# Windowed attention on one core: statistics of image 2 spread over eight pairs, the last pair and y handled by rows, wo moved in memory, waits of the tensor engine rearranged

## The chip, the core and the metric

The kernel runs on one core of one Trainium2 chip. The core has a tensor engine (PE, with its weight loads shown apart as PEld), a vector engine (DVE), a scalar engine (ACT), a GpSimd engine (POOL) and a queue engine (SP) that issues all data transfers here. Every engine works through its own instructions in order and waits on semaphores that the others raise. The metric is the device time of one execution in microseconds; before the change its median is 1995.39 us over 3 runs (1991.81 to 1995.92).

## What is computed

The input x has the shape (2, 128, 256, 256): two images, 128 rows each, 256 positions per row, 256 channels, in float32. Cut to what matters, the reference is:

```
g = group_norm(x)                 # 32 groups of 8 channels; mean and variance over a whole image
qkv = g @ w_in.T + b_in           # 256 -> 768; every image row is a sequence of 256 positions
scores = q @ k.T / sqrt(64)       # 4 heads of 64; only |i - j| <= 16 is kept
out = softmax(scores) @ v
y = out @ w_out.T + b_out
result = x + y
```

The group statistics of an image have to be known before its first projection, and each of the two images has its own.

## The kernel before

Two image rows are handled together: a *pair* is 512 positions, and there are 128 pairs, 64 for each image. Both matrices and activations are split into a high and a low part of the type fp32r, so that each projection product is three matmuls (`three`, line 484).

**One pair on the tensor engine** (`step`, line 602). For pair t it runs the projection of v(t) (12 matmuls of 512 columns), the scores of t, the product of the probabilities of t-1 with v (`weigh_v`, line 555, called PV below), the projections of q and k of t+1 (24 matmuls of 512 columns), and the output projection of t-1 (`project_out`, line 576, 24 matmuls of 256 columns, whose moving operands are `wo_hi` and `wo_lo`). This is a loop of 64 turns of two pairs. In the last turn q and k of a pair 128 that doesn't exist are computed too, and after the loop PV and the output projection of pair 127 are left.

**One pair on the vector engine** (`step`, line 1003). It turns v(t), adds the mask to the scores, finds the peaks, makes the low part of the attention output of t-1 (`o_low`), turns x of t+3, takes a share of the statistics of image 2, divides the exponentials of the first row (`divide_exps(t, 0)`), takes a second share, does a piece of the closing sums (`gather`), adds y of t-1 to x (`keep_y`, line 940, one instruction for both rows), and divides the second row.

**The statistics of image 2** are taken while image 1 is computed. Image 2 comes in 16 chunks (`nat_x`), each in two halves of channels, 16 instructions `bn_stats` to a half. `nat_units` (line 322) says which pair takes what: pairs 0 to 3 a whole chunk each, 32 instructions; pairs 4 to 51 a quarter of a chunk each, 8 instructions. From pair 52 on `gather` (line 793) closes the sums, a step a pair, up to the scaled weights in pair 60; their high and low parts for image 2 are made in pairs 62 and 63.

**The other engines.** ACT copies k, q and the high part of the attention output out of PSUM and takes the exponentials, which it writes to PSUM (`exps`). POOL splits x(t+2) (`split_x`) and adds the bias to the residual (`residual`). SP loads x, the residual and the chunks of statistics, swaps halves of q and k, and stores the result of a pair (`store`, line 411). After its last pair POOL raises `x_wrapped` once more (line 768), which the tensor engine's projection of pair 128 waits for.

Of the kernel before, what the change touches and what calls it, by code (L numbers as in the profile page):

```python
# [13 lines left out]
P = 128  # L14
# [6 lines left out]
KB = 64  # L21
# [51 lines left out]
def banded_attention(nc, x, w_in_t, w_out_t, b_in_c, b_out_r, mask_d, unit_d, average_d, spread_d, out):  # L73
# [44 lines left out]
    with ExitStack() as ctx:  # L118
# [49 lines left out]
        sb("half", [P, LINE])  # L168
# [94 lines left out]
        y_kept = sem("y_kept")  # L263
        y_out = [sem(f"y_out{i}") for i in range(2)]
# [14 lines left out]
        UNUSED = 1  # L279

# [41 lines left out]
        def nat_units(t, b):  # L322

            if b == 1 or t.turn is None and t.fixed >= SUMS:
                return []
            if t.turn is None and t.fixed < EARLY:
                return [(t.fixed, k, (0, 1)) for k in range(KH)]
            n = (t - EARLY).fixed
            return [((t - EARLY).over(LATER) + EARLY, n // 2 % KH, (n % 2,))]

        @block.sync
        def _(sp):
# [78 lines left out]
            def store(pair):  # L411
                sp.wait_ge(y_kept, (pair + NONE_Y).counts())
# [15 lines left out]
            store(Pair(PAIRS - 1))  # L428
            for at in range(2):
                sp.wait_ge(y_out[at], 16 * (PAIRS // 2))  # L430

        @block.tensor
        def _(pe):
# [61 lines left out]
            def project_q(pair):  # L495
                weights_split(pair, 1)
                pe.wait_ge(x_wrapped, pair.counts())
                if at_step(pair, 0):
                    pe.wait_ge(stat_taken, 4 * CHUNKS)
                else:  # L500

                    pe.wait_ge(v_turned, (pair - 1 + NONE_V).counts())
# [52 lines left out]
            def weigh_v(pair):  # L555
                pe.wait_ge(p_turned, pair.counts(2) + NONE_P)
                pe.wait_ge(v_turned, (pair + NONE_V).counts())

                pe.wait_ge(olo_made, (pair - 1 + NONE_O).counts())
# [4 lines left out]
                for m in list(range(0, HB + 1, 2)) + list(range(1, HB, 2)):  # L564
                    first, end = max(m - 1, 0), min(m + 1, HB)
                    for s in range(TOGETHER):
# [9 lines left out]
            def project_out(pair):  # L576
                pe.wait_ge(olo_made, (pair + NONE_O).counts())
                for u in range(2):
# [12 lines left out]
                last.then_inc(y_done, 1)  # L591
# [9 lines left out]

            def step(t):
                project_v(t)
                scores(t)
                weigh_v(t - 1)
# [8 lines left out]
            weigh_v(Pair(PAIRS - 1))  # L614
            project_out(Pair(PAIRS - 1))

        @block.scalar
        def _(act):
# [33 lines left out]
            def exponent(pair, s):  # L652

                act.wait_ge(peak_found, pair.counts())
# [13 lines left out]
            def o_high(pair):  # L668
                act.wait_ge(o_done, (pair + UNUSED).counts())
                act.wait_ge(y_done, (pair - 1 + UNUSED).counts())  # L670
                act.activation(oT[:, 0].rearrange("p k (s q) -> p (k s) q", q=SEQ), ps_o[:, :, 0:SEQ],  # L671
                               ACT.Identity).then_inc(ohi_made, 1)

# [20 lines left out]
            def step(t, b):  # L694

                if at_step(t, HALF - 1):
                    act.wait_ge(v_done, HALF)
                    split_w(1, 2)
                if exists(t + 2):
# [20 lines left out]

            act.sem_inc(q_kept, KH)
            o_high(Pair(PAIRS - 1))

        @block.gpsimd
        def _(pool):
# [35 lines left out]
            def step(t, b):  # L761
                if exists(t + 2):
                    split_x(t + 2)
                residual(t)

            main(pool, step)

            pool.sem_inc(x_wrapped, 1)  # L768

        @block.vector  # L770
        def _(dve):
# [148 lines left out]

            def find_peaks(pair):
# [17 lines left out]

            def keep_y(pair):  # L940
                dve.wait_ge(res_made, pair.counts())
                dve.wait_ge(y_done, (pair + UNUSED).counts())
                y = res[:, pair.slot(2)].rearrange("p t c -> p (t c)")
                dve.tensor_tensor(y, ring[:, bank_set(pair.slot(2))].rearrange("p s c -> p (s c)"), y, ALU.add  # L944
                                  ).then_inc(y_kept, 1)

            def divide_exps(pair, s):
# [4 lines left out]
                dve.tensor_reduce(sums, exps[:, banks], AX_X, ALU.add).then_inc(total_made, 1)  # L952
# [103 lines left out]
```

## Time and profile before

| | us |
|---|---|
| median of 3 runs | 1995.39 |
| profiled execution, its own time | 1996.36 |
| its span, first to last instruction | 1994.6 |
| PE busy | 1947.4 |
| DVE busy | 1671.6 |
| ACT busy | 1077.1 |
| POOL busy | 775.2 |

A row of the timeline gives the start, the time until the end of the last of a run of like instructions, the engine, the line, the operation with output and input, the count, and in brackets the idle time ahead of it with what ended it. Matmuls overlap, so the start of the next group says more than the modelled end of one.

### The profile page before, as it was taken

Reading aid. Unit: us, or ns where it says so; the run is one execution under the profiler, and the core shown is the slowest. Engines: PE = TensorE matmul, PEld = TensorE weight load, DVE = VectorE, ACT = ScalarE, POOL = GpSimd, SP = SyncE. Lnnn points to the kernel's source line nnn. Section 1 sums busy time; section 2 is a strip of 40 time slices with the busy share of each in tenths; the row PEclk is TensorE's granted clock in tenths of the full one; section 3 lists DMA queues with packets and bytes.
Section 4 is the critical chain, followed back from the end, with each engine's and each line's share of the span. In section 5 each row is a group of like instructions: output and inputs, shape, how many; then the busy total and the mean of one; then the engine's idle time right before and its main releaser. Section 6 shows DMA issues by size and latency. Waiting matters only on the chain.

```text
span 1994.6 us, 100450 instructions
## 1 busy us (share of the span) xinstructions
PE 1947.4 (98%) x43220; PEld 1678.3 (84%) x43220; DVE 1671.6 (84%) x2502; ACT 1077.1 (54%) x2836; POOL 775.2 (39%) x514
## 2 busy tenths in 40 slices
PE   7888999999999999999999999999999999999998
PEld 7767888888888888888888888888888888888887
DVE  8979898989898998988888877878787878778775
ACT  0044555565656565555656565555656565655553
POOL 0033443444444444434344443434344444444340
PEclk9989999999999999999999999999999999999999
DMA  9968666667666766655554555555555555555542
GB/s 391 354 172 246 180 183 191 186 170 199 181 188 170 197 181 181 179 151 148 141 157 133 156 140 153 146 148 152 139 160 139 156 138 156 139 155 144 150 128 86
DMA packets 551720, 342.19 MB, mean 172 GB/s; under 512 B 284304, under 2 KB 547344, under 8 KB 547600
## 3 DMA queue, kind: packets, MB, share of 16 engines
q1 hardware_dynamic: 551696, 341.93, 61.6%
q8 instruction: 8, 0.13, 0.0%
q14 instruction: 16, 0.13, 0.0%
HBM read 203.43 MB, written 67.11 MB: 136 GB/s over the span
## 4 chain that ended last, share of the span: by engine, by line
PE 90%; DVE 4%; DMA 3%; issue 2%; ACT 1%; SPq 0%; POOL 0%; DVEq 0%; ACTq 0%; POOLq 0%
PE ring L435 78%; PE ps_o L435 11%; DMA stat_x<-in_x 3%; PE ring L446 1%; DVE nat_moments L780 1%; DVE res L944 0%; DVE prob L957 0%; DVE x_turn L911 0%; DVE total L952 0%; DVE probT L962 0%; DVE moments L773 0%; DVE oT L936 0%; ACT ps_o L664 0%; DMA res<-in_x 0%; DMA out<-res 0%
## 5 line engine op out<-in xcount | busy, mean ns | idle before, releaser
L435 PE MATMUL ring<-xT,w_hi 128*128 128x512 f32 x3088 | 980.5, 399 | 3.0 <-POOLq L768 2.2
L435 PEld LDWEIGHTS ring<-xT,w_hi 128*128 128x128 f32 x3088 | 563.1, 189 | 126.0 <-POOLq L768 2.4
L664 ACT ACTIVATE ps_o<-score,peak 128x64 f32<-128x64 f32 x2048 | 508.9, 306 | 190.5 <-DVE oT L936 184.8
L435 PE MATMUL ring<-xT,w_lo 128*128 128x512 f32 x1544 | 608.5, 394 | 0.0
L671 ACT ACTIVATE oT<-ps_o 128x1024 fp32r<-128x1024 f32 x128 | 131.5, 1027 | 612.4 <-PE ps_o L435 612.4
L729 POOL TENSOR_TENSOR res<-res,b_out 128x1024 f32<-128x1024 f32 x128 | 308.4, 2410 | 372.2 <-DMA res<-in_x 372.2
L742 POOL CAST xT<-x_turn 128x1024 fp32r<-128x1024 f32 x127 | 132.1, 1040 | 685.4 <-PE ring L435 672.2
L435 PE MATMUL ring<-wo_hi,oT 128*128 128x256 f32 x2064 | 386.6, 280 | 2.4 <-DVE oT L936 2.4
L435 PEld LDWEIGHTS ring<-xT,w_lo 128*128 128x128 f32 x1544 | 290.7, 188 | 67.0
L435 PEld LDWEIGHTS ring<-wo_hi,oT 128*128 128x128 f32 x2064 | 325.3, 189 | 8.1 <-DVE oT L936 2.6
L944 DVE TENSOR_TENSOR res<-ring,res 128x1024 f32<-128x1024 f32 x128 | 156.7, 1224 | 180.9 <-PE ring L435 180.6
L744 POOL TENSOR_TENSOR xT<-x_turn,xT 128x1024 fp32r<-128x1024 f32 x127 | 303.4, 2389 | 10.2
L435 PE MATMUL ring<-wo_lo,oT 128*128 128x256 f32 x1032 | 288.6, 280 | 0.0
L952 DVE TENSOR_REDUCE total<-ps_o 128x8 f32<-128x512 f32 x256 | 174.8, 683 | 82.7 <-ACT ps_o L664 82.7
L435 PE MATMUL ps_o<-probT,v_sb 32*64 32x64 f32 (+1 forms) x18576 | 226.6, 234 | 12.2 <-issue 7.2
L435 PEld LDWEIGHTS ps_o<-probT,v_sb 32*64 32x64 f32 x18576 | 208.8, 131 | 24.5 <-issue 13.1
L435 PEld LDWEIGHTS ring<-k_swap,q_swap 64*32 64x32 f32 x8192 | 160.5, 105 | 52.1 <-issue 52.1
L634 ACT ACTIVATE x_turn<-x_turn,neg_mean 128x1024 f32<-128x1024 f32 x128 | 147.2, 1150 | 94.6 <-DVE neg_mean L870 90.8
L435 PEld LDWEIGHTS ring<-wo_lo,oT 128*128 128x128 f32 x1032 | 193.8, 188 | 5.3
L962 DVE STREAM_TRANSPOSE probT<-prob 128x512 f32<-128x512 f32 x256 | 182.1, 711 | 8.7
L435 PE MATMUL ring<-k_swap,q_swap 64*32 64x64 f32 x8192 | 181.1, 225 | 5.4 <-issue 4.3
L435 PE MATMUL ring<-k_sb,q_sb 64*32 64x64 f32 x8192 | 186.3, 226 | 0.0
(85 smaller groups left out, 1893.4 us busy)
## 6 DMA issues: line engine op xcount, KB each, us to landing
xr<-in_x SPq DMA_DIRECT2D x512, 128.0 KB, 3.2
res<-in_x SPq DMA_DIRECT2D x128, 512.0 KB, 4.0
out<-res SPq DMA_DIRECT2D x128, 512.0 KB, 3.4
k_swap<-k_sb SPq DMA_DIRECT2D x256, 144.0 KB, 2.4
stat_x<-in_x SPq DMA_DIRECT2D x32, 1024.0 KB, 7.3
nat_x<-in_x SPq DMA_DIRECT2D x32, 1024.0 KB, 6.1
q_swap<-q_sb SPq DMA_DIRECT2D x256, 128.0 KB, 2.3
w_in<-in_w_in_t SPq DMA_DIRECT2D x1, 768.0 KB, 8.3
```

The costliest lines, as they stand in the source:

```text
L435: return pe.matmul(o, l, r, start=start, stop=stop)
L446: last = pe.transpose(ring[:, bank, P * j:P * (j + 1)], stat_x[:, n, 4 * u + j].rearrange("p (l k) -> p k l", k=KH)[:, k], unit[:])
L634: act.activation(x_turn[:], x_turn[:], ACT.Identity, bias=neg_mean[b][:, 0:1]).then_inc(x_centred, 1)
L664: last = act.activation(exps[:, n // BB, n % BB], score[:, n], ACT.Exp, bias=peak[:, n:n + 1], scale=-1.0)
L671: act.activation(oT[:, 0].rearrange("p k (s q) -> p (k s) q", q=SEQ), ps_o[:, :, 0:SEQ], ACT.Identity).then_inc(ohi_made, 1)
L729: pool.tensor_tensor(res[:, at], res[:, at], b_out[:].unsqueeze(1).broadcast_to([P, TT, C]), ALU.add).then_inc(res_made, 1)
L742: pool.tensor_copy(xT[:, h, 0, :, HALO:HALO + RING], x_turn[:]).then_inc(xhi_made, 1)
L744: pool.tensor_tensor(xT[:, h, 1, :, HALO:HALO + RING], x_turn[:], xT[:, h, 0, :, HALO:HALO + RING].bitcast(F32), ALU.subtract).then_inc(xl ...
L780: last = dve.bn_stats(nat_moments[:, HG * k + g, bass.ds(chunk, 1)] .rearrange("p a e s -> p (a e s)"), nat_x[:, k, :, GS * g:GS * (g + 1)])
L944: dve.tensor_tensor(y, ring[:, bank_set(pair.slot(2))].rearrange("p s c -> p (s c)"), y, ALU.add).then_inc(y_kept, 1)
L952: dve.tensor_reduce(sums, exps[:, banks], AX_X, ALU.add).then_inc(total_made, 1)
L962: dve.transpose(probT[:, cols], prob[:, cols]).then_inc(p_turned, 1)
```

## The change

- `EARLY` is 8: pairs 0 to 7 take half a chunk each, 16 instructions, where pairs 0 to 3 took 32 and pairs 4 to 7 took 8. The quarters follow from pair 8 to pair 55. The closing sums begin at pair 56; two pieces fall on pair 56, two on pair 57, and the end of the variance and the scaling of the weights both on pair 61.
- `keep_y` is two instructions, one a row, each waiting for its row of the output projection, which now signals twice.
- `wo_hi` and `wo_lo` move by 384 bytes in each partition: from 320 to 192 modulo 512. What lies behind them moves along.
- On the tensor engine PV waits for one semaphore in place of three, with its value computed at the start of the step; the scores no longer wait for k, which the projection of v already waits for, but for the x of the next pair, which the projection of q waited for.
- The last pair has its own steps: mask, peaks, exponentials (written to SBUF), PV, output projection, y and the store go by rows, ACT and POOL raise the counts that pair 128 asks for earlier, and the last store is two.

```
-    EARLY = 4
+    EARLY = 8
+    EARLY_CHUNKS = EARLY // KH
-    LOOP0, LOOP0_END = EARLY, EARLY + LATER * (NATS - EARLY)
+    LOOP0, LOOP0_END = EARLY, EARLY + LATER * (NATS - EARLY_CHUNKS)
-    MEANS_SUMMED, LEVEL, SQUARE, LANES, TURN, MEET, SPREAD, SCALE = (SUMS + n for n in range(1, 9))
+    MEANS_SUMMED, LEVEL, SQUARE, LANES, TURN, MEET, SPREAD, SCALE = (SUMS + n for n in (0, 1, 1, 2, 3, 4, 5, 5))
...
-        sb("half", [P, LINE])
+        sb("apart", [P, 7 * LINE])
         wo_hi = sb("wo_hi", [P, TOGETHER, KH, C], F32R)
...
-                return [(t.fixed, k, (0, 1)) for k in range(KH)]
+                return [(t.fixed // KH, t.fixed % KH, (0, 1))]
...
             def scores(pair):
-                pe.wait_ge(k_kept, pair.counts(KH))
                 pe.wait_ge(swapped, pair.counts(SWAPS * 16))
-                pe.wait_ge(y_kept, (pair - 2 + NONE_Y).counts())
+                pe.wait_ge(y_kept, (pair - 2 + NONE_Y).counts(TOGETHER))
+                pe.wait_ge(x_wrapped, (pair + 1).counts())
...
-            def weigh_v(pair):
-                pe.wait_ge(p_turned, pair.counts(2) + NONE_P)
-                pe.wait_ge(v_turned, (pair + NONE_V).counts())
-                pe.wait_ge(olo_made, (pair - 1 + NONE_O).counts())
+            def weigh_v(pair, turned, rows=(0, 1)):
+                pe.wait_ge(p_turned, turned)
...
-            weigh_v(Pair(PAIRS - 1))
-            project_out(Pair(PAIRS - 1))
+            for s in range(TOGETHER):
+                weigh_v(Pair(LAST), 2 * LAST + s + 1 + NONE_P, (s,))
+            for s in range(TOGETHER):
+                project_out(Pair(LAST), (s,))
...
+                if at_step(t, LAST):
+                    act.wait_ge(q_kept, PAIRS * KH)
+                    act.sem_inc(q_kept, KH)
+                    exponent(t, 0)
+                    o_high(t - 1)
+                    exponent(t, 1)
+                    return
...
+                if at_step(t, LAST - 1):
+                    pool.wait_ge(x_wrapped, PAIRS)
+                    pool.sem_inc(x_wrapped, 1)
                 residual(t)
             main(pool, step)
-            pool.sem_inc(x_wrapped, 1)
...
+            def keep_y_row(pair, s):
+                dve.wait_ge(res_made, pair.counts())
+                dve.wait_ge(y_done, (pair + UNUSED).over(1) * TOGETHER + s + 1)
+                y = res[:, pair.slot(2), TT // 2 * s:TT // 2 * (s + 1)].rearrange("p t c -> p (t c)")
+                dve.tensor_tensor(y, ring[:, KH * pair.slot(2) + s], y, ALU.add).then_inc(y_kept, 1)
...
+            def last_step(t):
+                turn_v(t)
+                mask_and_peak_by_rows(t)
+                divide_exps(t, 0)
+                o_low(t - 1)
+                divide_exps(t, 1)
+                keep_y(t - 1)
+                for s in range(TOGETHER):
+                    o_low_row(t, s)
+                for s in range(TOGETHER):
+                    keep_y_row(t, s)
```

The vector engine in pair 1 of the kernel before, from the share of statistics to the second row of the softmax:

```order
L780 BN_STATS nat_moments<-nat_x 128x6 [waits nat_in0]
L780 BN_STATS nat_moments<-nat_x 128x6 x15
L952 TENSOR_REDUCE total<-ps_o 128x8 [waits exp_done]
L954 RECIPROCAL total<-total 128x8 [waits total_made]
L957 TENSOR_TENSOR prob<-ps_o,total 128x512 [waits total_inverted]
L962 STREAM_TRANSPOSE probT<-prob 128x512 [waits o_done,p_made]
L780 BN_STATS nat_moments<-nat_x 128x6 [waits nat_in1]
L780 BN_STATS nat_moments<-nat_x 128x6 x15
L944 TENSOR_TENSOR res<-ring,res 128x1024 [waits y_done,res_made]
L952 TENSOR_REDUCE total<-ps_o 128x8 [waits exp_done]
```

The same place of the vector engine in the changed kernel:

```order
L822 BN_STATS nat_moments<-nat_x 128x6 [waits nat_in1]
L822 BN_STATS nat_moments<-nat_x 128x6 x15
L1021 TENSOR_REDUCE total<-ps_o 128x8 [waits exp_done]
L1023 RECIPROCAL total<-total 128x8 [waits total_made]
L1025 TENSOR_TENSOR prob<-ps_o,total 128x512 [waits total_inverted]
L1030 STREAM_TRANSPOSE probT<-prob 128x512 [waits o_done,p_made]
L1007 TENSOR_TENSOR res<-ring,res 128x512 [waits y_done,res_made] x2
L1021 TENSOR_REDUCE total<-ps_o 128x8 [waits exp_done]
```

The second group of 16 `bn_stats` ahead of `keep_y` (the row that writes `res`) is gone, and `keep_y` is two instructions of 512.

The tensor engine in its loop before, from the last group of scores (`ring<-k_sb,q_sb`) over PV (`ps_o<-probT,v_sb`) to the projection of q (`ring<-xT,w_hi`):

```order
L435 MATMUL ring<-k_sb,q_sb 32x64 x4
L435 MATMUL ps_o<-probT,v_sb 64x32 [waits olo_made,p_turned,v_turned]
L435 MATMUL ps_o<-probT,v_sb 64x32 x7
L435 MATMUL ps_o<-probT,v_sb 64x64 x24
L435 MATMUL ps_o<-probT,v_sb 64x32 x8
L435 MATMUL ps_o<-probT,v_sb 64x64 x32
L497 REGISTER_ALU
L435 MATMUL ring<-xT,w_hi 128x512 [waits v_turned,x_wrapped]
```

The same place of the tensor engine in the changed kernel:

```order
L444 MATMUL ring<-k_sb,q_sb 32x64 x4
L444 MATMUL ps_o<-probT,v_sb 64x32 [waits p_turned]
L444 MATMUL ps_o<-probT,v_sb 64x32 x7
L444 MATMUL ps_o<-probT,v_sb 64x64 x24
L444 MATMUL ps_o<-probT,v_sb 64x32 x8
L444 MATMUL ps_o<-probT,v_sb 64x64 x32
L444 MATMUL ring<-xT,w_hi 128x512 [waits v_turned]
```

Two waits are gone at PV, one wait and one register instruction behind it. (A row here stands for two matmuls of the trace, since a plain float32 matmul runs in two passes.) The wait on `x_wrapped` stands ahead of the scores now.

The end of the vector engine's program before, from the low part of pair 126 on (`oT`):

```order
L936 TENSOR_TENSOR oT<-ps_o,oT 128x1024 [waits ohi_made]
L952 TENSOR_REDUCE total<-ps_o 128x8 [waits exp_done]
L954 RECIPROCAL total<-total 128x8 [waits total_made]
L957 TENSOR_TENSOR prob<-ps_o,total 128x512 [waits total_inverted]
L962 STREAM_TRANSPOSE probT<-prob 128x512 [waits o_done,p_made]
L952 TENSOR_REDUCE total<-ps_o 128x8 [waits exp_done]
L954 RECIPROCAL total<-total 128x8 [waits total_made]
L957 TENSOR_TENSOR prob<-ps_o,total 128x512 [waits total_inverted]
L962 STREAM_TRANSPOSE probT<-prob 128x512 [waits o_done,p_made]
L944 TENSOR_TENSOR res<-ring,res 128x1024 [waits y_done,res_made]
L936 TENSOR_TENSOR oT<-ps_o,oT 128x1024 [waits ohi_made]
L944 TENSOR_TENSOR res<-ring,res 128x1024 [waits y_done,res_made]
```

The end of the vector engine's program in the changed kernel, from the softmax of the first row of pair 127 to the last y:

```order
L1030 STREAM_TRANSPOSE probT<-prob 128x512 [waits o_done,p_made]
L991 TENSOR_TENSOR oT<-ps_o,oT 128x1024 [waits ohi_made]
L1021 TENSOR_REDUCE total<-prob 128x8 [waits exp_done]
L1023 RECIPROCAL total<-total 128x8 [waits total_made]
L1025 TENSOR_TENSOR prob<-prob,total 128x512 [waits total_inverted]
L1030 STREAM_TRANSPOSE probT<-prob 128x512 [waits o_done,p_made]
L1007 TENSOR_TENSOR res<-ring,res 128x512 [waits y_done,res_made] x2
L999 TENSOR_TENSOR oT<-ps_o,oT 128x256 [waits ohi_made]
L999 TENSOR_TENSOR oT<-ps_o,oT 128x256
L999 TENSOR_TENSOR oT<-ps_o,oT 128x256 [waits ohi_made]
L999 TENSOR_TENSOR oT<-ps_o,oT 128x256
L1007 TENSOR_TENSOR res<-ring,res 128x512 [waits y_done,res_made] x2
```

The low part of pair 126 stands behind the first row's softmax of pair 127 now, where it stood ahead of it, and the low part and y of pair 127 are in pieces of a row.

## Rows read from the trace of the kernel before

**Rows 1.** The page: busy time, share of the span, and count by engine.
```profile
PE 1947.4 (98%) x43220; PEld 1678.3 (84%) x43220; DVE 1671.6 (84%) x2502; ACT 1077.1 (54%) x2836; POOL 775.2 (39%) x514
```
**Rows 2.** Timeline of PE, one pair: start, length, group, idle ahead.
```profile
1013.04 0.26 PE L435 MATMUL ring<-k_swap,q_swap 64*32 64x64 f32 x4
...
1016.12 0.74 PE L435 MATMUL ring<-xT,w_hi 128*128 128x512 f32 x2
...
1021.77 0.28 PE L435 MATMUL ring<-wo_hi,oT 128*128 128x256 f32 x1
...
1024.59 0.63 PE L435 MATMUL ring<-xT,w_hi 128*128 128x512 f32 x2
...
1027.46 0.26 PE L435 MATMUL ring<-k_swap,q_swap 64*32 64x64 f32 x4
```
**Rows 3.** Stretches: length, busy (count) of PE, PEld, DVE, ACT, POOL; clock, DMA.
```profile
1500.00:1644.20 144.20, 144.20 (x3323) 124.32 (x3322) 114.82 (x140) 83.07 (x222) 60.86 (x40) 1.00 0.56 148
1985.30:1988.60 3.30, 3.22 (x15) 3.22 (x16) 0.03 (x1) 0.00 (x0) 0.00 (x0) 0.50 0.03 7
```
**Rows 4.** Groups by line and shape: busy us, mean ns, idle ahead.
```profile
L435 PE MATMUL ring<-wo_hi,oT 128*128 128x256 f32 x2064 | 386.6, 280 | 2.4 <-DVE oT L936 2.4
L957 DVE TENSOR_TENSOR prob<-ps_o,total 128x512 f32<-128x512 f32 x256 | 177.0, 691 | 8.8
L944 DVE TENSOR_TENSOR res<-ring,res 128x1024 f32<-128x1024 f32 x128 | 156.7, 1224 | 180.9 <-PE ring L435 180.6
L435 PE MATMUL ps_o<-probT,v_sb 32*64 32x32 f32 x4128 | 103.5, 226 | 9.6 <-DVE probT L962 5.0 <-issue 4.6
L808 DVE TENSOR_TENSOR stat_x<-nat_moments,lane_stat 128x1024 f32<-128x1024 f32 x1 | 1.5, 1544 | 0.0
L798 DVE TENSOR_REDUCE nat_square<-nat_moments 128x32 f32<-128x1024 f32 x1 | 1.5, 1518 | 0.0
L812 DVE TENSOR_TENSOR stat_x<-stat_x 128x1024 f32<-128x1024 f32 x1 | 1.2, 1183 | 0.0
```
**Rows 5.** Timeline of DVE, pair 2.
```profile
154.90 1.21 DVE L930 STREAM_TRANSPOSE v_sb<-ring 128x1024 f32<-128x1024 f32 x1
...
166.04 3.15 DVE L780 BATCH_NORM_STATS2 nat_moments<-nat_x 128x6 f32<-128x128 f32 x16
...
172.55 1.21 DVE L930 STREAM_TRANSPOSE v_sb<-ring 128x1024 f32<-128x1024 f32 x1
```
**Rows 6.** Timeline of PE in the first pairs.
```profile
138.17 1.46 PE L435 MATMUL ps_o<-probT,v_sb 32*64 32x32 f32 x74 [4.64 <-issue]
...
152.77 0.26 PE L435 MATMUL ring<-k_swap,q_swap 64*32 64x64 f32 x4 [0.71 <-issue]
...
247.06 0.26 PE L435 MATMUL ring<-k_swap,q_swap 64*32 64x64 f32 x4
```
**Rows 7.** Timeline of PE, PV of pairs 59 and 62.
```profile
1000.01 0.30 PE L435 MATMUL ps_o<-probT,v_sb 32*64 32x32 f32 x10 [1.55 <-DVE probT L962]
...
1044.16 0.28 PE L435 MATMUL ps_o<-probT,v_sb 32*64 32x32 f32 x6 [0.80 <-DVE probT L962]
```
**Rows 8.** Timeline of DVE, pairs 60 and 62.
```profile
1008.92 1.63 DVE L892 TENSOR_SCALAR w_scaled<-w_in,rstd 128x256 f32<-128x256 f32 x6
...
1039.28 1.23 DVE L944 TENSOR_TENSOR res<-ring,res 128x1024 f32<-128x1024 f32 x1 [1.75 <-PE ring L435]
```
**Rows 9.** Timeline of PE, the last 25 us.
```profile
1971.04 0.75 PE L435 MATMUL ring<-xT,w_hi 128*128 128x512 f32 x2 [2.22 <-POOLq L768]
...
1978.23 0.28 PE L435 MATMUL ring<-wo_hi,oT 128*128 128x256 f32 x1
...
1981.14 1.82 PE L435 MATMUL ps_o<-probT,v_sb 32*64 32x32 f32 x144
1985.38 0.58 PE L435 MATMUL ring<-wo_hi,oT 128*128 128x256 f32 x1 [2.42 <-DVE oT L936]
```
**Rows 10.** Timeline of DVE, its last instruction.
```profile
1990.05 1.23 DVE L944 TENSOR_TENSOR res<-ring,res 128x1024 f32<-128x1024 f32 x1 [4.72 <-PE ring L435]
```

More of the change, by code:

```diff
@@ L411, in store @@
             def store(pair):
-                sp.wait_ge(y_kept, (pair + NONE_Y).counts())
+                sp.wait_ge(y_kept, (pair + NONE_Y).counts(TOGETHER))
                 at = pair.slot(2)
@@ L427, in _ @@
             main(sp, step, LOOP0_END - LATER, LOOP1_END - BODY)
-            store(Pair(PAIRS - 1))
-            for at in range(2):
-                sp.wait_ge(y_out[at], 16 * (PAIRS // 2))
+            at = LAST % 2
+            for u in range(TOGETHER):
+                sp.wait_ge(y_kept, (LAST + NONE_Y) * TOGETHER + u + 1)
+                rows = slice(TT // 2 * u, TT // 2 * (u + 1))
+                sp.dma_start(out_pairs[:, LAST:LAST + 1, rows], res[:, at:at + 1, rows]).then_inc(y_out[at], 16)
+            sp.wait_ge(y_out[1 - at], 16 * (PAIRS // 2))
+            sp.wait_ge(y_out[at], 16 * (PAIRS // 2 + 1))
         @block.tensor
@@ L496, in project_q @@
                 weights_split(pair, 1)
-                pe.wait_ge(x_wrapped, pair.counts())
                 if at_step(pair, 0):
+                    pe.wait_ge(x_wrapped, 1)
                     pe.wait_ge(stat_taken, 4 * CHUNKS)
@@ L565, in weigh_v @@
                     first, end = max(m - 1, 0), min(m + 1, HB)
-                    for s in range(TOGETHER):
+                    for s in rows:
                         for h in range(HEADS):
@@ L574, in weigh_v, with project_out @@
                 last.then_inc(o_done, 1)
-            def project_out(pair):
-                pe.wait_ge(olo_made, (pair + NONE_O).counts())
-                for u in range(2):
+            def project_out(pair, rows=(0, 1)):
+                pe.wait_ge(olo_made, (pair + NONE_O).counts() + rows[0])
+                for u in rows:
                     if exists(pair + 2):
@@ L652, in exponent @@
             def exponent(pair, s):
+                if at_step(pair, LAST):
+                    act.wait_ge(last_peak, s + 1)
+                    act.wait_ge(p_turned, (pair - 1).over(1) * 2 + s + 1 + NONE_P)
+                    for n in range(HB * s, HB * (s + 1)):
+                        last = act.activation(prob[:, KB * n:KB * (n + 1)], score[:, n], ACT.Exp,
+                                              bias=peak[:, n:n + 1], scale=-1.0)
+                    last.then_inc(exp_done, 1)
+                    return
                 act.wait_ge(peak_found, pair.counts())
@@ L938, in o_low, with o_low_row @@
                                   ).then_inc(olo_made, 1)
-            def keep_y(pair):
[L941 to L945, printed above, removed]
+            def o_low_row(pair, s):
+                dve.wait_ge(ohi_made, pair.counts() + s)
+                part = slice(SEQ * s, SEQ * (s + 1))
+                for k in range(KH):
+                    last = dve.tensor_tensor(oT[:, 1, k, part], ps_o[:, TOGETHER * k + s, 0:SEQ],
+                                             oT[:, 0, k, part].bitcast(F32), ALU.subtract)
+                last.then_inc(olo_made, 1)
+            def keep_y_row(pair, s):
[3 more added lines that the diff above has]
+                dve.tensor_tensor(y, ring[:, KH * pair.slot(2) + s], y, ALU.add).then_inc(y_kept, 1)
+            def keep_y(pair):
+                for s in range(TOGETHER):
+                    keep_y_row(pair, s)
             def divide_exps(pair, s):
@@ L1024, in step @@
                     low_w(1, 1)
-                if not at_step(t, PAIRS - 1):
-                    divide_exps(t, 1)
+                divide_exps(t, 1)
             main(dve, step, LOOP0_END, LOOP1_END - BODY)
-            o_low(Pair(PAIRS - 1))
-            keep_y(Pair(PAIRS - 1))
 def kernel(**inputs):
```

51 lines of the change are left out of this document (39 added, 12 removed).

## The prediction

> **What bounds the kernel now.** I read the page first. PE is busy 98% of the span, DVE 84%, ACT and POOL far less [rows 1]. A share over the whole span doesn't say where the lost 2% lies, so next comes the table of stretches: in ten pairs of image 2, 1500 to 1644.2, PE is busy 144.20 of 144.20 us, DVE 114.82 [rows 3]. The timeline of PE gives the same period, from the scores of one pair to those of the next: 1027.46 - 1013.04 = 14.42 us [rows 2]. So in the steady state only a change in how fast PE itself works can move the time. What other engines cause can be recovered at three places alone: the first pairs, where DVE takes the statistics; the closing of the sums, where PE stalls at PV [rows 7]; and the end [rows 9].
>
> **Statistics, half a chunk in each of eight pairs.** In pair 2 DVE is the bound: 172.55 - 154.90 = 17.65 us from one `turn_v` to the next, with two groups of 16 `bn_stats` at 3.15 each [rows 5]. The changed order removes one group, and adds a second instruction to `keep_y`. A 512-wide tensor_tensor takes 691 ns, the 1024-wide `keep_y` 1224 [rows 4], so two rows cost 1382, +0.16. The new DVE pair is 17.65 - 3.15 + 0.16 = 14.66 us against PE's 14.42: the two are almost level, and 8 x 0.24 = 2 us is all that DVE can fall behind. From the scores of pair 2 to those of pair 8 it was 247.06 - 152.77 = 94.29 us [rows 6]. Six pairs at 14.42 are 86.5, at 14.66 they are 88.0. I take 87.9: -6.4, ends -6.3 and -7.8. The 0.71 ahead of the scores of pair 2 [rows 6] stood behind the same late `keep_y`: -0.7. The 4.64 us "issue" in the first PV [rows 6] is a wait for nothing that the profile shows. As half as many loads of chunks are in flight then, I take -1 (0 to -2). Start: -8.1, ends -7.0 and -10.5.
>
> The Trainium skill ("Runtime: NRT & Kernel Launch", its part on instruction fetch) says that instructions come to an engine in blocks by DMA. By it the 4.64 us in first-run code is such a fetch, which lighter loads may shorten, but not remove; no row here shows a fetch, and the sum goes by the bounds 0 and -2.
>
> **The closing of the sums, two pieces in a pair.** DVE has 1.75 us of idle ahead of `keep_y` in a light pair [rows 8]. Because only the second row must now follow the second half of the output projection, some 0.5 more can be hidden: 2.2 in all. Pair 56 gets the sums of two pieces, 2 x 1518 ns [rows 4]: 3.04, 0.85 beyond the cover. Pair 57 gets 1.54 + 1.18 [rows 4] and by an estimate 0.14 of small steps: 2.86, 0.65 beyond. The stall of 1.55 us at the PV of pair 59 [rows 7], whose release DVE ran late because of pair 60's work, comes again a pair on with the 1.63 of scaling [rows 8] and the end of the variance in one pair: 0.3 worse. The 0.80 at PV 62 [rows 7] loses about 0.4. Sum +1.4, ends 0 and +3.
>
> **y by rows.** The +0.16 a pair lies in DVE's wait for y: 180.9 us over 128 pairs ahead of `keep_y` [rows 4], 1.4 a pair. I cost it at nothing outside the first eight pairs. Were that cover gone, it would be 120 x 0.16 = 19 us.
>
> **Fewer waits at PV.** Three become one, and one wait moves from q to the scores. What is queued behind the scores' wait on `x_wrapped` is all of PE's work; but x of the next pair was split a pair earlier, and k, q and y waits stand there already. In the whole run PE idles 9.6 us ahead of the first PV shape: 5.0 for `probT`, which is still waited for, and 4.6 "issue", the one stall of the first pairs [rows 4]. Nothing is charged to 126 other PVs, so I take 0. The bound on the gain is 0.1 us a pair hidden in modelled ends, 127 x 0.1 = -13; the one on the loss is a register step that shows nowhere now, +1.
>
> **wo_hi and wo_lo moved.** This touches 24 x 128 = 3072 matmuls of 256 columns, so one ns of a matmul is 3.07 us. From the first of wo to the projection of v, 24 take 1024.59 - 1021.77 = 2.82 us: 117.5 ns each [rows 2]. The mean of 280 in the table by lines is a length of overlapped matmuls and no spacing [rows 4]. A stream of 256 columns at the upper of the two clocks, 2.4 GHz, is 106.7 ns, so 10.8 ns go to something else. At the lower clock, 1.2 GHz, 15 matmuls take 3.22 us, 215 ns [rows 3], against a stream of 213: there nothing is lost. An excess that goes at half the clock may be a collision in memory, which an address can move, or a cost of the start that hides. The 24 matmuls of q and k with 512 columns take (1021.77 - 1016.12) / 24 = 235 ns [rows 2], against 213.3: an excess of 22. Bounds by these rows: excess gone, 3072 x -10.8 = -33 us; excess as for q and k, 3072 x 11 = +34. The row nearest to it is its own, so I take 0.
>
> The Trainium skill ("TensorE: Matmul & The Clock Gate", step-by-step and back-to-back parts) gives the moving stream and the next weights a read port each, so that loading doesn't take from the running matmul. By that rule the place of wo is worth nothing, which agrees with the 0 taken; its figure for the spacing, N/2.4 + some 2.5 ns, would be 109 here (an estimate from that page), and the 117.5 of [rows 2] says that 8 ns are left to explain. That is why placement keeps a chance in both directions below.
>
> **The end.** PE waits 2.22 us for the last `x_wrapped`, which POOL raised after its last pair [rows 9]; raised a step earlier, it is gone. Much of it only moves the next wait: the softmax of pair 127 sets the PV at 1981.14 [rows 9]. By rows, the first row's exponentials begin after half the mask and half the peaks, the exponentials lie in SBUF, and the low part of pair 126 moves behind the first row's softmax: I put the start of V(127) at 3.5 us earlier, and count no more of the 2.22 than that holds: -3.5, ends -1 and -4. From PV to the output projection it was 1985.38 - 1981.14 = 4.24 us with 2.42 of it a wait for `oT` [rows 9]; with a row's PV followed by its own high and low parts, the first half's are made beside the second half's PV: -1.1. The projection of 127 ran at half clock, granted 0.50 [rows 3]: 1990.05 - 1985.38 = 4.67 us [rows 9, 10]. It had been idle 2.42 before. At full clock it is 24 x 117.5 = 2.82: -1.8 if the clock stays up, 0 if not; I take -1.7. The last y takes 0.69 in place of 1.23 us [rows 4, 10]: -0.5, and the store of half a pair -0.3. Sum -7.1, ends -4.5 and -8.5. Here DVE's new order also delays `olo_made` of pair 126: its output projection, which began at 1978.23 [rows 9], waits for it, and that is already in the 3.5.
>
> **The sum.** -8.1 + 1.4 - 7.1 = -13.8. The profiled execution took 1996.36 us, of which the span is 1994.6; the rest around it I leave. 1996.36 - 13.8 = 1982.6, and the median of the runs lies 0.97 lower: 1981.5. The ends of the start, closing and end terms together give 1976 to 1987.
>
> **Rivals.** *A, wo falls into a worse place* (slower). For it: there is an excess of 10.8, and q and k show 22 in this same kernel. Against: nothing shows that the address makes it. Its price is 3.07 us per ns; the gain of 13.9 is used up at 4.5 ns, and from 5.8 ns on the kernel is slower by more than 4 us. At 8 ns: 1981.5 + 24.6 = 2006. *B, wo falls into a better place.* The same reasons; excess from 10.8 to 5, -17.5: 1964. *C, the PV waits cost PE time that the rows don't show*: 0.1 us a pair, 1981.5 - 12.7 = 1969. Against: 126 PVs without a wait in the trace. *D, the ends don't pay*: the clock drops at the end as before (+1.7), V(127) gains 1 and not 3.5 (+2.5), the second `keep_y` row costs more beside ACT and the first pairs run at 15.1 (+3): 1988.7. For it: DVE at 14.66 has no slack there. That the change doesn't do what it says is excluded for the statistics by the order of DVE's program, where one group is gone.
>
> **How the numbers follow.** 0.2%, 4 us, is about what a measurement of this kernel can tell from no change. The forecast 62%, its own range 1976 to 1987; A 11%, B 13%, C 5%, D 9%. Faster by over 4 us, below 1991.4: the forecast, B and C, all but a tenth of D and a few hundredths of A (a loss under 3.2 ns): 0.87. Within: the rest of D and the middle of A, 0.07. Slower: A beyond 5.8 ns, 0.06. The range leaves out about 1 in 10 above 1992 (A from 3.4 ns on) and 1 in 10 below 1967 (B's larger half).
>
> **What would show it.** In the changed kernel's timeline of PE, the scores of pair 8 come near 239, not 247; DVE's pair 2 is near 14.7 long. A light pair remains 14.42 and the 24 matmuls of wo 2.82 long: that one difference decides A and B; the same period with another gap between scores and PV decides C. Stalls at PV stand with pairs 56, 57, 61 and 62, and sum to some 4 us where they were 2.4. At the end no wait on POOLq, a granted clock that stays at 1.00 through the output projection of 127, and the last y about 7 us nearer to the scores of 127. The prediction is wrong if the steady period changes at all: by 0.1 us it is 13 us.

## The result and the profile after

The changed kernel takes 1967.74 us, the median of 4 runs (1964.39 to 1969.74); the kernel before took 1993.6 in 4 runs (1991.66 to 1995.92). The ratio is 0.9875, 95% interval 0.9856 to 0.9894: 21 to 29 us less. Forecast were 1981.5, 13.9 less than the 1995.39 that was the median before at that time. The way was right, the size was not. By its time alone 1967.74 lies between rival B (1964) and rival C (1969); the rows below decide for B, since the group of wo got shorter and the way from the scores over PV did not.

The profiled execution is the shortest of the four, 1964.39, with a span of 1962.6, and that of before lay above its median: the spans differ by 32.0 us, 6 more than the medians. What follows divides these 32.0. The start of the scores in both timelines of PE splits the span:

| stretch | before | after | difference | forecast |
|---|---|---|---|---|
| start to the scores of pair 0 | 112.37 | 111.27 | -1.1 | 0 |
| pairs 0 to 8 | 134.69 | 125.15 | -9.5 | -8.1 |
| pairs 8 to 56 | 692.24 | 685.69 | -6.6 | 0 |
| pairs 56 to 64 (closing sums) | 117.89 | 119.16 | +1.3 | +1.4 |
| pairs 64 to 127 | 908.47 | 899.65 | -8.8 | 0 |
| scores of 127 to the end | 28.94 | 21.68 | -7.3 | -7.1 |

The two stretches of light pairs, with a forecast of 0, hold 15.4 us. The first row's -1.1 lies inside what the later kernels show there without a known cause (109.7 to 114.5 for the scores of pair 0). The page after, engine by engine (busy, share of the span, count):

```profile
PE 1924.9 (98%) x43220; PEld 1662.7 (85%) x43220; DVE 1710.7 (87%) x2635; ACT 1077.3 (55%) x2839; POOL 774.6 (39%) x514
```

PE does the same 43220 matmuls in 22.5 us less busy time [rows 1]. That already says that not waits alone went: PE became faster at its work. The timeline of PE over one pair shows where:

```profile
1498.25 0.26 PE L444 MATMUL ring<-k_swap,q_swap 64*32 64x64 f32 x4
...
1501.33 0.74 PE L444 MATMUL ring<-xT,w_hi 128*128 128x512 f32 x2
...
1504.22 0.62 PE L444 MATMUL ring<-xT,w_hi 128*128 128x512 f32 x2
...
1506.96 0.28 PE L444 MATMUL ring<-wo_hi,oT 128*128 128x256 f32 x1
...
1509.69 0.62 PE L444 MATMUL ring<-xT,w_hi 128*128 128x512 f32 x2
...
1512.53 0.26 PE L444 MATMUL ring<-k_swap,q_swap 64*32 64x64 f32 x4
```

The period is 1512.53 - 1498.25 = 14.28 us. The 24 matmuls of wo take 1509.69 - 1506.96 = 2.73 where they took 2.82, the 12 of v with the gap to the scores 2.84 where they took 2.87 [rows 2]. q and k take 5.63; scores and PV are unchanged. The stretch of ten pairs (columns as in [rows 3]) remains full:

```profile
1500.00:1642.80 142.80, 142.80 (x3340) 123.45 (x3324) 118.96 (x151) 83.08 (x220) 60.70 (x41) 1.00 0.56 149
```

Ten pairs need 142.80 and not 144.20; DVE is busier, 118.96, and still has room. Groups by line and shape:

```profile
L444 PE MATMUL ring<-wo_hi,oT 128*128 128x256 f32 x2064 | 374.7, 277 | 1.2 <-DVE oT L999 0.6 <-DVE oT L991 0.6
L1007 DVE TENSOR_TENSOR res<-ring,res 128x512 f32<-128x512 f32 x256 | 173.8, 683 | 85.4 <-PE ring L444 85.3
L444 PE MATMUL ps_o<-probT,v_sb 32*64 32x32 f32 x4128 | 103.8, 226 | 7.1 <-issue 3.6 <-DVE probT L1030 3.4
```

`keep_y` costs 173.8 in place of 156.7, 17 us more, and its idle time falls from 180.9 to 85.4 [rows 4]: the cover was there. In the first pairs DVE (it turns v of pairs 2, 3 and 4) and PE:

```profile
149.59 1.21 DVE L985 STREAM_TRANSPOSE v_sb<-ring 128x1024 f32<-128x1024 f32 x1
...
164.64 1.21 DVE L985 STREAM_TRANSPOSE v_sb<-ring 128x1024 f32<-128x1024 f32 x1
...
179.27 1.21 DVE L985 STREAM_TRANSPOSE v_sb<-ring 128x1024 f32<-128x1024 f32 x1
```

```profile
115.49 1.82 PE L444 MATMUL ps_o<-probT,v_sb 32*64 32x64 f32 x122 [2.36 <-issue]
...
135.54 0.31 PE L444 MATMUL ps_o<-probT,v_sb 32*64 32x32 f32 x8 [3.58 <-issue]
...
149.23 0.26 PE L444 MATMUL ring<-k_swap,q_swap 64*32 64x64 f32 x4
...
236.42 0.26 PE L444 MATMUL ring<-k_swap,q_swap 64*32 64x64 f32 x4
```

Pair 2 of DVE takes 164.64 - 149.59 = 15.05 (14.66 forecast; 17.65 before [rows 5]), pair 3 179.27 - 164.64 = 14.63, and so do pairs 4 to 7. The issue stall of pair 1 fell from 4.64 [rows 6] to 3.58, the 1 us that was guessed. The prediction says that no row shows a fetch of instructions; the trace has one. The page before counts 8 packets on a DMA queue `q8 instruction`. One of them, 16 KiB, runs from 135.77 to 136.66 us, inside the stall (133.53 to 138.17); in the changed kernel one runs from 132.61 to 133.82, inside 131.96 to 135.54. That packet took longer there and not shorter, 1.21 for 0.89 us, but it began sooner after the stall's start, 0.65 for 2.24 us. So the 1 us is not shown to come from lighter loads. From the scores of pair 2 to those of pair 8 it is 87.19 us; forecast 87.9. At the closing sums PE waits here:

```profile
938.72 1.73 PE L444 MATMUL ps_o<-probT,v_sb 32*64 32x32 f32 x144 [0.74 <-DVE probT L1030]
...
952.06 0.26 PE L444 MATMUL ring<-k_swap,q_swap 64*32 64x64 f32 x4 [0.24 <-DVE res L1007]
...
954.27 1.74 PE L444 MATMUL ps_o<-probT,v_sb 32*64 32x32 f32 x144 [0.74 <-DVE probT L1030]
...
1011.26 0.26 PE L444 MATMUL ring<-k_swap,q_swap 64*32 64x64 f32 x4 [1.04 <-DVE res L1007]
...
1013.47 1.74 PE L444 MATMUL ps_o<-probT,v_sb 32*64 32x32 f32 x144 [0.74 <-DVE probT L1030]
...
1028.24 1.73 PE L444 MATMUL ps_o<-probT,v_sb 32*64 32x32 f32 x144 [0.27 <-DVE probT L1030]
```

PV waits at the pairs that were forecast (56, 57, 61 and 62), 2.49 us in all where it was 2.35 [rows 7], but the scores wait too, for `res`, 1.28 us: where DVE is late with y, PE is stopped a step before PV. The end on PE, and the last instruction of DVE (the clock granted from 1956.1 to 1959.3 is 1.00):

```profile
1940.92 0.26 PE L444 MATMUL ring<-k_swap,q_swap 64*32 64x64 f32 x4
...
1944.01 0.74 PE L444 MATMUL ring<-xT,w_hi 128*128 128x512 f32 x2
...
1950.35 0.38 PE L444 MATMUL ring<-wo_hi,oT 128*128 128x256 f32 x1 [0.55 <-DVE oT L991]
...
1953.27 2.23 PE L444 MATMUL ps_o<-probT,v_sb 32*64 32x32 f32 x144
...
1956.12 0.38 PE L444 MATMUL ring<-wo_hi,oT 128*128 128x256 f32 x1 [0.62 <-DVE oT L999]
```

```profile
1959.32 0.69 DVE L1007 TENSOR_TENSOR res<-ring,res 128x512 f32<-128x512 f32 x1 [0.72 <-PE ring L444]
```

The 2.22 us for POOL [rows 9] are gone, and the wait for `oT` ahead of the last projection is 0.62, not 2.42. In its place stands a short wait at 1950.35, for the low part of pair 126, which DVE does later now.

### The profile page after: what moved, and what is told of

Its sections match the earlier page's. It is cut to its first block, busy times and chain, and to the rows that moved or that the text cites. A ratio compares the mean times of both kernels' runs of the same rounds, so it can differ in the third digit from the quotient of the medians.

```text
span 1962.6 us, 100352 instructions
## 1 busy us (share of the span) xinstructions
PE 1924.9 (98%) x43220; PEld 1662.7 (85%) x43220; DVE 1710.7 (87%) x2635; ACT 1077.3 (55%) x2839; POOL 774.6 (39%) x514
## 4 chain that ended last, share of the span: by engine, by line
PE 88%; DVE 7%; DMA 2%; issue 2%; ACT 1%; SPq 0%; DVEq 0%; ACTq 0%
PE ring L444 75%; PE ps_o L444 10%; DMA stat_x<-in_x 2%; PE ring L455 2%; DVE prob L1025 1%; DVE res L1007 1%; DVE total L1021 1%; DVE nat_moments L822 1%; DVE oT L991 1%; DVE v_sb L985 1%; DVE score L960 1%; ACT ps_o L689 0%; DVE peak L978 0%; DVE x_turn L953 0%; DVE probT L1030 0%
## 5 line engine op out<-in xcount | busy, mean ns | idle before, releaser
L444 PE MATMUL ring<-wo_hi,oT 128*128 128x256 f32 x2064 | 374.7, 277 | 1.2 <-DVE oT L999 0.6
L444 PEld LDWEIGHTS ring<-wo_hi,oT 128*128 128x128 f32 x2064 | 321.1, 188 | 8.0 <-ACT q_sb L666 1.6
L1007 DVE TENSOR_TENSOR res<-ring,res 128x512 f32<-128x512 f32 x256 | 173.8, 683 | 85.4 <-PE ring L444 85.3
```

The lines of the kernel that those rows point to most:

```text
L444: return pe.matmul(o, l, r, start=start, stop=stop)
L1007: dve.tensor_tensor(y, ring[:, KH * pair.slot(2) + s], y, ALU.add).then_inc(y_kept, 1)
```

## The experiments

Theory P: the missed 15 us come from the place of wo. Its rivals: the tensor engine's rewritten waits (W), or a mixture with y by rows (M). Four kernels take the change apart.

**The place of wo, alone.** `sb("half", [P, LINE])` becomes `sb("apart", [P, 7 * LINE])` in the kernel before.

> The kernel before with wo_hi and wo_lo moved by 384 bytes and nothing else. In the changed kernel the period of a pair fell from 14.42 to 14.28 us: 0.09 in the 24 matmuls of wo, 0.04 in the 12 of v behind them, 0.02 in the 24 of q and k. Theory P (the place of wo makes all of it): period 14.28, 24 matmuls of wo in 2.74, time 1993.6 - 0.14 x 126 = 1976. Theory W (the rewritten waits and signals of the tensor engine, or y by rows, make it): period 14.42, 24 in 2.82, time 1993.6 within 2 us. Theory M (mixed: the place makes the 0.09 in wo, the rest comes from y by rows): period 14.33, time 1982.

1978.88 us, ratio 0.9927 (0.9911 to 0.9944). Timeline of PE, the first of wo, of v, and of the scores:

```profile
1500.50 0.28 PE L435 MATMUL ring<-wo_hi,oT 128*128 128x256 f32 x1
...
1503.23 0.62 PE L435 MATMUL ring<-xT,w_hi 128*128 128x512 f32 x2
...
1506.07 0.26 PE L435 MATMUL ring<-k_swap,q_swap 64*32 64x64 f32 x4
...
1514.78 0.28 PE L435 MATMUL ring<-wo_hi,oT 128*128 128x256 f32 x1
```

2.73, 2.84 and a period of 14.28, exactly the changed kernel's: theory P. The time is 3 above P's 1976. The medians over the light pairs (table below) give 0.086 us less for wo and 0.037 for v, 15.7 us in 128 pairs, against 14.7 measured; the 0.02 of q and k, which P counted too, come and go without a move of wo.

**Everything but the place.** The changed kernel with `sb("apart", [P, LINE])`.

> The changed kernel with wo_hi and wo_lo back at 320 modulo 512. Theory P: period 14.42, 24 matmuls of wo in 2.82, time 1967.7 + 17 = 1985; in this case the rest of the change makes the 8 to 9 us that are left. Theory W: period 14.28, time 1968. Theory M: period 14.36, time 1978.

1981.43, ratio 0.994 (0.9924 to 0.9957). The same rows of its timeline give 2.82 and 2.87 again:

```profile
1506.26 0.28 PE L444 MATMUL ring<-wo_hi,oT 128*128 128x256 f32 x1
...
1509.08 0.63 PE L444 MATMUL ring<-xT,w_hi 128*128 128x512 f32 x2
...
1511.95 0.26 PE L444 MATMUL ring<-k_swap,q_swap 64*32 64x64 f32 x4
...
1520.68 0.28 PE L444 MATMUL ring<-wo_hi,oT 128*128 128x256 f32 x1
```

Without the place, the gain is 12 us, near the 14 of the forecast and 3.6 more than P asked for (1985); 0.9927 x 0.994 = 0.9867 is the whole within its interval.

**y by rows, alone.** `keep_y` as two `keep_y_row`, `y_done` and `y_kept` counted by rows.

> The kernel before with y added and signalled by rows and nothing else. Theory P: period 14.42, time 1993.6 + 1 (0.16 us more on the vector engine in each of the first pairs, where it is the bound, hidden elsewhere). Theory W or M with y by rows as the cause in the 12 matmuls of v: period 14.38, time 1993.6 - 0.04 x 120 = 1989.

1990.01, ratio 0.9979 (0.9969 to 0.9988): 4 us faster, where +1 was expected by P. The 24 of wo and the 12 of v are as before (2.82, 2.87), so it isn't M. In its profile 2.6 of the 3.7 us come after the scores of pair 127, mostly since the projection of "pair 128" ran at full clock here (granted 1.00 from 1969.1 to 1974.8; 5.7 from its first matmul to the first of wo, 7.2 before [rows 9]). This part of the miss is not settled.

**The waits, alone.**

```
-                pe.wait_ge(p_turned, pair.counts(2) + NONE_P)
-                pe.wait_ge(v_turned, (pair + NONE_V).counts())
-                pe.wait_ge(olo_made, (pair - 1 + NONE_O).counts())
+                pe.wait_ge(p_turned, turned)
```

with the rest of the edits of that group, and the last count for x raised in POOL's step 126.

> The kernel before with the rearranged waits of the tensor engine alone (one wait at PV in place of three, its value computed at the start of the step, the wait for x ahead of the scores, the last count for x raised a step earlier). Theory P: period 14.42, and at most the 2.2 us of the wait near the end gone: 1991 to 1994. Theory W: period 14.28 to 14.38, time 1976 to 1989.

1991.31, ratio 0.9988 (0.9979 to 0.9998). The period is 14.41. Fewer waits at PV cost and give nothing in a pair; the 2.3 us lie at the end, where POOL's count comes in time (25.76 from the scores of pair 127 to the end of the span, 28.94 before).

**Whose place?** wo moved and the small tensors behind it moved with it. The next kernels move one of them, with gaps that leave the other where it was modulo 512, and try other places. The edit, for 192 (7 lines of 64 bytes ahead, 2 behind; for 0, 64, 128 and 448 it is 4, 5, 6 and 3 ahead, and 9 in all; where the rest alone moves, 1 ahead and 6 behind):

```
-        sb("half", [P, LINE])
+        sb("apart", [P, 7 * LINE])
...
         wo_lo = sb("wo_lo", [P, TOGETHER, KH, C], F32R)
+        sb("behind", [P, 2 * LINE])
```

> The kernel before with wo at 192 modulo 512, and a gap behind wo that leaves all small tensors behind it (peak, total, biases) where they were modulo 512. Theory P1 (wo's own place makes both terms: 0.086 us in the 24 matmuls of wo and 0.037 in the 12 of v that follow): period 14.28. Theory P2 (wo's place makes the first, the place of the small tensors, which vector and scalar engine read while v runs, the second): period 14.32, 24 of wo in 2.74, scores 2.87 after the first of v.

> The kernel before with wo where it was, and the small tensors behind it moved by 384 bytes. P1: period 14.41, as with y by rows alone; P2: 14.37, the 12 of v 0.037 shorter and the 24 of wo as before.

> The kernel before with wo at 0 modulo 512, where oT and xT begin too, the rest unmoved modulo 512. Theory C (matmul reads of wo collide with those of oT's weight loads at some distance of the two, 320 being a bad one and 192 a good one): an equal residue is either clearly better than 2.74 or clearly worse than 2.82 for the 24 of wo. Theory H (192 is one of many good places, 320 one of few bad ones): 2.74.

> The kernel before with wo at 64 modulo 512, the rest unmoved modulo 512. If what counts is the residue modulo 256 (320 and 64 are the same there), 24 of wo take 2.82 and the period is 14.41; if it is the residue modulo 512, they differ.

> The kernel before with wo at 448 modulo 512, the rest unmoved modulo 512. 64 gave the same as 320: if the residue modulo 256 counts, 448 is the same as 192: 24 of wo in 2.74, period 14.28 to 14.31. If 192 is a single good place: 2.82 or more, period 14.40 to 14.45.

> The kernel before with wo at 128 modulo 512, the rest unmoved modulo 512. 0 took 2.86 for the 24 of wo, 64 and 320 took 2.82, 192 took 2.74. If there is one worst distance (equal places) and the farther the better: 2.74 to 2.80, since 128 is farthest from 0 modulo 256. If the residue modulo 128 counts: 2.86 as with 0, period 14.45.

> The kernel before with oT, whose columns are the weights in the output projection, moved by 128 bytes; wo stays at 320 modulo 512 and everything else stays where it was modulo 512. Theory R (what counts is the distance of wo from oT, which is 192 now as in the changed kernel): 24 matmuls of wo in 2.74 us, the 12 of v behind them 2.83 from first to the scores, period 14.28 to 14.31. Theory A (the place of wo itself counts): 2.82, 2.87, period 14.40 to 14.42.

The edit for oT in the kernel before:

```
+        sb("ahead", [P, 2 * LINE])
         oT = sb("oT", [P, 2, KH, RING], F32R)
+        sb("after_oT", [P, 6 * LINE])
```

One execution of each. The distance is wo's address less oT's, modulo 256; times are medians over the light pairs, from the starts of the matmuls in the traces:

| kernel | distance | 24 of wo | v to scores | period | time |
|---|---|---|---|---|---|
| before | 64 | 2.822 | 2.870 | 14.420 | 1996.36 |
| rest_moved_wo_not | 64 | 2.822 | 2.870 | 14.400 | 1994.18 |
| wo_at_64 | 64 | 2.822 | 2.870 | 14.420 | 1994.63 |
| wo_at_0 | 0 | 2.863 | 2.882 | 14.453 | 1998.27 |
| wo_at_128 | 128 | 2.852 | 2.844 | 14.440 | 1999.72 |
| wo_moved_rest_not | 192 | 2.736 | 2.833 | 14.313 | 1986.18 |
| wo_at_448 | 192 | 2.736 | 2.833 | 14.280 | 1980.97 |
| oT_moved | 192 | 2.737 | 2.834 | 14.287 | 1978.63 |

P1 and not P2: the small tensors have no part in wo and v. The period of wo_moved_rest_not, 14.313, would fit P2's 14.32, but its v is short; it is q and k that take longer there, 5.652 for 5.623 in wo_at_448, and that is 3.7 of the 5 to 8 us by which it is slower than the other two at 192. The residue modulo 256 counts (64 as 320, 448 as 192), 0 is the worst place, and 128 is bad too, so that "the farther the better" fell. oT_moved decides most: wo stays where it was before, its partner in the matmul moves, and the whole gain is there. In its timeline:

```profile
1501.22 0.28 PE L437 MATMUL ring<-wo_hi,oT 128*128 128x256 f32 x1
...
1503.95 0.62 PE L437 MATMUL ring<-xT,w_hi 128*128 128x512 f32 x2
...
1506.79 0.26 PE L437 MATMUL ring<-k_swap,q_swap 64*32 64x64 f32 x4
```

So it is the distance between the moving operand and the weights (theory R), not the place of wo (A). All slices of oT lie alike modulo 256, and all of wo too, so these runs don't tell whether it is a matmul's own weights that count or those loaded for the next one while it streams.

**The statistics, alone.** `EARLY = 8` and the table of closing steps, in the kernel before.

> The kernel before with the statistics over eight pairs and the closing sums as in the changed kernel, and nothing else. By the prediction: -8.1 in the first eight pairs, +1.4 at the closing sums: 1993.6 - 6.7 = 1987. By what the changed kernel's trace shows, -9 and +2.4: 1987 too, with 2.4 us more at the PV of pairs 56 to 61 than before. If the first pairs' gain depended on the moved wo or on the rewritten waits: 1991 or more.

1984.46, ratio 0.9957 (0.994 to 0.9973): -8.5, of which the forecast had -6.7. The scores of pair 8 start at 236.15, against 247.06 [rows 6].

**A finer place, and q, k, v.** The first is the changed kernel with `sb("apart", [P, 120])` and as much behind wo, the second has 2 lines ahead of `xT` and 6 behind.

> The changed kernel with wo at 224 modulo 512, half way between a good place (192) and a bad one (0 modulo 256), the rest unmoved modulo 512. If places act in steps of 64 bytes: 24 of wo in 2.74, period 14.28. If the distance counts finer: between 2.74 and 2.86, period 14.30 to 14.45.

1976.37 in one execution. 24 of wo take 2.838, the period is 14.387: between 192 and 256 it is worse than 192 by 0.10 us a group; the step is finer than 64 bytes.

> The changed kernel with xT, the moving operand of q, k and v, moved by 128 bytes, all else where it was modulo 512. From moving operand to weights the distance modulo 256 becomes 192 for q (64 in the changed kernel) and 64 for k and v (192 there). Theory R (the distance counts for all projections): k and v slower by the 3.6 ns of wo for each 256 columns, 24 x 4 to 7 ns = 0.10 to 0.17 us, q faster by some 0.03: period 14.35 to 14.42. Theory O (it matters for wo alone, and v got faster for another reason): 14.28.

1969.95 in one execution, period 14.333: k, v and q together 0.06 slower, less than R asked, more than O (that the distance matters for wo alone). q did not become faster. v takes 2.854, which no other kernel shows, so xT's place seems to matter for it. q and k take 5.665, hardly outside the 5.61 to 5.65 that they take where nothing of theirs was moved; for them nothing is shown.

> The changed kernel with the weights of q 128 bytes further, so that q too has a distance of 192; k and v keep theirs. Theory R: the first 12 of the 24 matmuls of q and k come down to the 228 ns of the last: 24 in 5.59 instead of 5.62, period 14.25, time 1967.7 - 0.03 x 127 = 1964. If q's first matmuls are slow because other engines work beside them: period 14.28, time 1968.

```
-        first = P * m + (LINE if m >= KH else 0)
+        first = P * m + (5 * LINE if m >= KH else 2 * LINE)
```

1970.25, ratio 0.9884 (0.9868 to 0.9901), period 14.28: no gain. The first of q, of k and of wo in its timeline:

```profile
1501.14 0.73 PE L444 MATMUL ring<-xT,w_hi 128*128 128x512 f32 x2
...
1503.98 0.63 PE L444 MATMUL ring<-xT,w_hi 128*128 128x512 f32 x2
...
1506.76 0.28 PE L444 MATMUL ring<-wo_hi,oT 128*128 128x256 f32 x1
```

q takes 2.84 (2.89 in the changed kernel, 1504.22 - 1501.33), faster as R said, though not by as much; but k, whose distance modulo 256 is the same as before (its weights, like v's, are 256 bytes further), takes 2.78 in place of 2.74. What q won, k lost; v kept its 2.833.

**The last pair.** The changed kernel with the last pair's steps of before.

> The changed kernel without the steps of the last pair by rows (mask, exponentials, PV, projection, store of pair 127 as before); statistics, place of wo, waits and y by rows as changed. By the prediction's term for the end: 1967.7 + 7 = 1975, with the stretch from the scores of pair 127 to the end of the span 7.3 us longer than in the changed kernel. If the gain there only moved work that the earlier end hid: 1968 to 1971.

1968.49, ratio 0.9874 (0.9858 to 0.9891): as the changed kernel. The expectation of 1975 was wrong. But the equal medians don't say that the last pair's steps give nothing. In the profiles no_tail's span is 2.8 longer, 1965.4: its end is 1.9 longer (23.5 from the scores of 127), its light pairs are 3.7 longer, with a period of 14.313, since q and k take 5.652 in place of 5.623, and the start is 2.5 shorter. The last two stretches lie ahead of the last pair. The scores of 127, PV and projection of 127 in its timeline:

```profile
1941.87 0.26 PE L436 MATMUL ring<-k_swap,q_swap 64*32 64x64 f32 x4
...
1954.20 1.75 PE L436 MATMUL ps_o<-probT,v_sb 32*64 32x32 f32 x144 [0.69 <-DVE probT L968]
1958.32 0.39 PE L436 MATMUL ring<-wo_hi,oT 128*128 128x256 f32 x1 [2.37 <-DVE oT L938]
```

From the scores to PV it is 12.33 us, in the changed kernel 1953.27 - 1940.92 = 12.35, before 15.5: the softmax by rows gives nothing there. The 1.9 come behind: 4.12 from PV to the projection (2.85 in the changed kernel), and 7.08 from there to the end (6.47). The end of the kernel with the waits alone (pv_waits_alone) says what brought PV forward by 3.1 (its timeline, then the table of stretches):

```profile
1976.61 1.75 PE L435 MATMUL ps_o<-probT,v_sb 32*64 32x32 f32 x144 [0.70 <-DVE probT L963]
1980.73 0.39 PE L435 MATMUL ring<-wo_hi,oT 128*128 128x256 f32 x1 [2.37 <-DVE oT L937]
```

```profile
1980.70:1985.00 4.30, 4.27 (x23) 4.27 (x24) 0.00 (x0) 0.00 (x0) 0.00 (x0) 0.60 0.02 7
```

Its scores of 127 start at 1964.21: 12.40 to PV. So the 3.1 us come with this group of edits, of which POOL's earlier count is the one that PE's wait hung on. From PV of 126 to q it is 1.68 us in place of 3.96, the 2.2 of the wait; q and k take 5.62 in place of 7.19, which ran at a granted clock of 0.50 from 1971.7 to 1974.7 before; and 0.8 is lost again, mostly to a wait of PV for `probT`. The last projection ran here at a granted clock of 0.60, in no_tail at full clock (1.00 from 1958.3 to 1961.2) after the same wait of 2.37: full clock there doesn't need the last pair's steps, and what sets it stays open.

## Why the prediction was wrong, point by point

**The step that failed** is "wo_hi and wo_lo moved", priced at 0 since "the row nearest to it is its own". The excess of 10.8 ns was read rightly as something that an address can move or not, and B and A were priced with the right 3.07 us per ns. But that row was taken at the old place and says nothing of the new one, so the 0 had no reason behind it, although the prediction itself noted that the excess is gone at half the clock [rows 3] and that a collision in memory would do that. The excess of 22 ns in q and k, its other hint, is smaller than it looks: the first of their 24 spacings, behind PV, is 343 ns in the trace before (median of the light pairs), the others mean 230, an excess of 17. Measured: 117.6 to 114.0 ns a matmul, 2.736 / 24. 3072 x -3.6 = -11 us. The excess fell to 7.3 and not to the 5 of rival B, so by wo alone the time would be 1970; that the result came nearer to B's 1964 is partly luck, since another group added the rest.

**The second miss** is that a faster wo makes v faster: 0.037 a pair, 128 x 0.037 = -4.7 us, though none of v's tensors moved. It goes with wo in most kernels: 2.833 behind 2.736, 2.870 behind 2.822, 2.882 behind 2.863. The exceptions are 128 and 224, where a slow wo (2.852, 2.838) has a fast v behind it (2.844, 2.838). The starts of the single matmuls, as medians over the light pairs, say more: the later spacings of v repeat in threes, 229, 228, 226 ns behind a wo at a distance of 128, 192 or 224, and 232, 229, 236 behind one at 0 or 64, with v's tensors in the same place modulo 512. q and k know the same two rhythms: in q_weights_moved q has the first and k the second, in the changed kernel k has the first. So such a group falls into one of two rhythms by what ran before it, and doesn't simply take over its speed; why, inside PE, was not shown.

By the Trainium skill ("TensorE: Matmul & The Clock Gate", step-by-step part), weights and stream have a read port each, and a weight load doesn't steal from the running matmul. The prediction noted that this agrees with its 0. The runs here don't bear it out as a rule for placing tensors: with oT, the weights, alone moved, the same matmuls take 2.737 in place of 2.822 us. Whether the load takes from the stream was not shown.

**The statistics** were right in their mechanism: -9.5 for -8.1, DVE at 14.63 for 14.66 (15.05 in pair 2), the issue stall -1.1 for -1, where the reason given for it is not shown.

**The closing sums**: the stretch came out at +1.3 with eight pairs' shorter period in it, 8 x 0.14 = 1.1, so the stalls alone cost +2.4, not +1.4. The waits of PV, to which the forecast gave all of it, grew by 0.1 (2.49 for 2.35). What was missed is the scores' wait for y (0.24 and 1.04 us); the other 1.0 stands in no wait of the rows. y is the work that is pushed back in a pair with more statistics, and the scores ask for it before PV does. The +2.4 is inside the ends 0 to +3.

**The end** was right in sum, -7.3 for -7.1, and wrong in its parts; that the sum fits is luck. V(127), the start of the last PV, is 3.1 earlier (3.5 forecast), with POOL's earlier count and not by the softmax in rows. The way from PV to the projection, 2.85 for 4.24, gave -1.4 (-1.1 forecast). With the shorter last y (0.69 for 1.23) it is what the rows show of the last pair's steps, 1.9 us against no_tail; the medians differ by 0.8, too little to tell. The projection at full clock gave its 1.8, but no_tail has it too.

**y by rows and the waits at PV** at 0: right in the period (14.41 with each of them, 14.42 before). Rival C fell. In the kernels where nothing of q and k was moved they took 5.61 to 5.65 without a cause that the runs tell apart (5.642 before, 5.623 in the changed kernel); that is worth 2 to 5 us and was not settled. The runs of one kernel spread as far, 1964.39 to 1969.74, so it may belong to an execution and not to a kernel; with one trace of each this can't be told.

## What to carry to other kernels

When PE is full, compare the spacing of a long group of matmuls with its stream at the granted clock: a uniform excess in every matmul, which is gone at half clock, can be in part a matter of addresses, and is worth at most its count times its nanoseconds. Moving one operand by 64, 128 and 192 bytes is a small edit that shows it; what counts here is the distance between the moving operand and the weights, so either may move. Where an edit is credited with the end of a kernel, undo it alone: the sum can be right and the cause another edit. And compare the stretches of the two traces, not the medians alone: a stretch that has nothing to do with the edit can hide what the edit gave.

## What the runs showed of the hardware

- The matmuls of wo, 256 columns, took 119.3, 117.6, 118.8 and 114.0 ns each with moving operand and weights 0, 64, 128 and 192 bytes apart modulo 256, and 118.3 at 224 (24 of them divided).
- In the trace's records the next weight load starts 2.5 ns behind its matmul's start in the slow groups of wo (before), and 3.3 to 3.4 in the fast ones (wo_moved_alone, oT_moved), means over some 110 pairs. Which is cause and which effect isn't shown.
- A group's speed can depend on the group before it: v behind wo, k behind q, with spacings of 229, 228, 226 ns or of 232, 229, 236 for the same matmuls of 512 columns.
- A fetch of instructions can be seen in a trace: a 16 KiB packet on the queue `q8 instruction`, 135.77 to 136.66 us, inside a stall of PE of 4.64 us for which the rows name no releaser. Whether PE waited for it is not shown.
